# Gate statistics in two steps, the batch-norm chain inside the edge pass, and the first value product ahead of the short group

## The chip, the cores and the metric

The kernel runs on one core of a Trainium2 chip. The metric is device time in microseconds (us) for one execution, as the median of several runs. The engines are TensorE (PE; its weight loads are PEld), VectorE (DVE), ScalarE (ACT), GpSimd (POOL) and SyncE (SP, which issues most DMAs). Each has its own instruction stream, and they meet only at semaphores and, between two blocks of the program, at a barrier of all five.

## The reference, cut to what matters

A graph layer (20,000 edges, 625 nodes, 256 features) and then a mixture of eight experts. The change concerns the graph layer only, and in it the point where the gate's batch norm, which needs all the edges, stands between two passes over them:

```python
h = jnp.concatenate([x[dst], x[src], edge_attr], axis=1)
gate = sigmoid(_bn(silu(h @ W1f + b1f) @ W2f + b2f, g_int, beta_int))   # _bn: mean and variance over all edges
msg = gate * (silu(h @ W1m + b1m) @ W2m + b2m)
agg = segment_sum(msg, dst, num_segments=N)
return relu(x + _bn(agg, g_bn, beta_bn))
```

## The kernel before

The edges are cut into 40 groups: 39 of 512 edges and a last, short one of 32. The kernel has four blocks, with a barrier of all engines between each and the next: tables of node rows, the **edge pass**, the **message pass**, and the node update with the experts. In a product of fp32 data each operand is split into a high and a low part, and three products are summed (`PASSES`), so one 128x512 output over 256 features takes 6 matmuls of 512 columns, and the two halves of the features 12.

The **edge pass** takes the 40 groups in order, four of them to an iteration. For each group PE transposes the edge attributes into the banks `p_eaT`, runs the first layer into four banks (`first_layer`, `add_rows`), and the second layer of the gate into `p_z` (`second_layer`). ACT applies silu to the first layer, keeps the value half of it (`hv_st`), and copies the gate's raw values to `zg_st` (`copy_gates`). DVE makes the low parts and takes the statistics of the raw gates (`gate_statistics`, a bn_stats of 6 numbers per half and group, kept in `gate_stats`). SP stores `hv_st` and `zg_st` to HBM and loads the next attributes; in the last four groups it already loads the first four groups of the next pass into `hv` and `gate`. At the end of the pass ACT and POOL split the first two groups of `hv` (`hidden_hi` on ACT, `split_hidden` on POOL) into `hvT`.

The **message pass** starts, behind the barrier, with the batch norm: on DVE two bn_aggr over the statistics of all 40 groups (240 numbers per half), eps, and, after ACT's square root, the reciprocal and three small operations to the scale `tmp[:, 1]` and the bias `tmp[:, 3]`. The semaphore `chain` links these steps, `std2_ok` the square root and `bn_ok` the end. ACT loads the table of the square root with a dummy operation on `warm`, takes the square root, loads the table of the sigmoid, and computes the gates (`sigmoid`). Beside this, PE runs the value product of group 0 into `p_v`, 12 matmuls. DVE then clears `zeros`, copies it to `zeros_r`, reads which of the node tiles the group touches into registers (`flags`), and multiplies value by gate (`message`, to `msgT`). PE clears the sums `p_agg` with three matmuls of `zeros_r`. From there on, in each of the 40 steps, PE transposes the message into `p_msg`, runs the value product of the **next** group, and adds the messages of this group to the nodes (`p_agg`) with one-hot matrices.

All orders are written out by hand; each engine takes its instructions strictly in the order of its own function, and waits at the semaphores shown.

## Time and profile before

| What | Value |
|---|---|
| Median of 3 runs (lowest to highest) | 829.6 us (827.94 to 832.77) |
| The profiled execution: its time | 828.19 us |
| The profiled execution: span from first to last instruction | 826.4 us |
| Mean granted clock of TensorE over the span | 0.971 |
| PE busy / DVE / ACT / POOL | 94% / 63% / 55% / 54% |

Times in rows are from the start of the span; between the span and the execution's time lie 1.8 us. In the profile's slices PE is busy at nine tenths or more from the second twentieth of the span to its end, but for a few short stretches. One of these is the seam between the edge pass and the message pass, at 484 us, and all that the change moves lies within some 20 us around it. A busy PE is not a PE at full speed: the granted clock of TensorE (PEclk, 1.00 is 2.4 GHz and 0.50 is 1.2 GHz) has to be read beside it.

### The profile page before, as it was taken

The numbers are of one execution on the slowest core, as the hardware profiler recorded it, in microseconds if no ns is written. First come the engines' busy times: TensorE is split into PE (matmuls) and PEld (weight loads), VectorE is DVE, ScalarE is ACT, GpSimd is POOL, SyncE is SP. The second block draws the span as 40 slices with busy tenths as digits, with TensorE's granted clock in tenths as the row PEclk, the third lists the DMA queues.
The fourth block names the chain that finished last, engine by engine and source line by source line (L and its number), as shares of the span: only waits on it lengthen the run. The fifth ranks groups of instructions, "written<-read, shape, count | busy, mean of one in ns | idle before, by whom it ended". The sixth has DMA issues, their size and how long they took to land. (4 is left out here: it accounts for less than half of the span.)

```text
span 826.4 us, 14461 instructions
## 1 busy us (share of the span) xinstructions
PE 780.1 (94%) x4531; PEld 674.6 (82%) x4532; DVE 519.1 (63%) x897; ACT 450.7 (55%) x794; POOL 448.8 (54%) x381
## 2 busy tenths in 40 slices
PE   4869999999999999999999989999999994999998
PEld 3658888888888888888888878888888883899998
DVE  3346666566666565666655557778788877656664
ACT  2424555444555555455555467776767671747561
POOL 1377777777777777777777135555444461200000
PEclk9889999999999999999999989999999995999999
DMA  6779999999999999999999956666656642003101
GB/s 178 220 231 327 348 337 334 326 343 336 337 332 339 328 328 334 329 346 331 329 339 332 337 214 223 241 216 211 228 204 221 203 131 102 1 27 102 51 25 32
DMA packets 66430, 201.47 MB, mean 244 GB/s; under 512 B 9826, under 2 KB 17554, under 8 KB 66402
## 3 DMA queue, kind: packets, MB, share of 16 engines
q1 hardware_dynamic: 40266, 118.12, 40.5%
q0 software_dynamic: 25024, 81.94, 29.9%
q10 hardware_dynamic: 1112, 1.06, 0.5%
q8 instruction: 16, 0.26, 0.1%
q14 instruction: 12, 0.10, 0.0%
HBM read 155.93 MB, written 45.14 MB: 243 GB/s over the span
## 5 line engine op out<-in xcount | busy, mean ns | idle before, releaser
L119 POOL DMA_INDIRECT pre<-table_dst,idx x157 | 173.4, 1104 | 49.4 <-issue 47.5
L436 POOL DMA_INDIRECT from_src<-table_src,idx x157 | 156.3, 995 | 53.1 <-issue 47.0
L355 POOL TENSOR_TENSOR hvT_lo<-hv,hvT_hi 128x1024 fp32r<-128x1024 f32 x40 | 99.1, 2478 | 115.4 <-ACT hvT_hi L350 115.4
L567 PE MATMUL p_h<-eaT_hi,w_hi 128*128 128x512 f32 (+1 forms) x320 | 136.4, 426 | 1.5 <-DVE eaT_lo L492 1.5
L516 DVE TENSOR_TENSOR pre<-pre,from_src 128x512 f32<-128x512 f32 (+1 forms) x157 | 99.5, 694 | 50.2 <-DMA from_src<-table_src,idx 50.0
L567 PE MATMUL p_h<-eaT_hi,w_lo 128*128 128x512 f32 (+1 forms) x320 | 126.4, 395 | 0.0
L567 PE MATMUL p_h<-eaT_lo,w_hi 128*128 128x512 f32 (+1 forms) x320 | 126.1, 394 | 0.0
L530 DVE TENSOR_TENSOR h_lo<-h_full,h_hi 128x512 fp32r<-128x512 f32 (+1 forms) x80 | 54.4, 680 | 99.7 <-ACT h_full L471 99.5
L576 PEld LDWEIGHTS p_h<-ident,pre 128*128 128x128 f32 x628 | 79.5, 143 | 29.3 <-DVE pre L516 8.2
L576 PE MATMUL p_h<-ident,pre 128*128 128x128 f32 x628 | 96.3, 277 | 6.9 <-DVE pre L516 6.8
L470 ACT ACTIVATE h_hi<-p_h 128x512 fp32r<-128x512 f32 (+1 forms) x80 | 47.1, 589 | 95.8 <-PE p_h L576 95.8
L478 ACT ACTIVATE hv_st<-p_h 128x512 f32<-128x512 f32 (+1 forms) x80 | 47.1, 591 | 73.7 <-PE p_h L576 73.7
L457 ACT COPY zg_st<-p_z 128x512 f32<-128x512 f32 (+1 forms) x80 | 46.2, 578 | 62.0 <-PE p_z L589 62.0
L498 DVE BATCH_NORM_STATS2 gate_stats<-zg_st 128x512 f32 (+2 forms) x80 | 53.8, 678 | 34.0 <-ACT zg_st L457 33.8
L567 PEld LDWEIGHTS p_h<-eaT_hi,w_lo 128*128 128x128 f32 x320 | 61.0, 191 | 14.4
L768 DVE SCALAR_TENSOR_TENSOR msgT<-p_v,vecs,gate 128x512 f32<-128x512 f32 (+1 forms) x80 | 56.6, 735 | 24.0 <-ACT gate L704 15.1
L567 PEld LDWEIGHTS p_h<-eaT_hi,w_hi 128*128 128x128 f32 x320 | 61.0, 191 | 10.6 <-issue 1.9
L822 PE MATMUL p_v<-hvT_hi,w2v_hi 128*128 128x512 f32 (+1 forms) x160 | 67.0, 418 | 2.2 <-POOL hvT_lo L355 2.2
L567 PEld LDWEIGHTS p_h<-eaT_lo,w_hi 128*128 128x128 f32 x320 | 61.3, 192 | 8.9
L589 PE MATMUL p_z<-h_hi,w2g_hi 128*128 128x512 f32 (+1 forms) x160 | 66.1, 413 | 0.3 <-DVE h_lo L530 0.3
L822 PE MATMUL p_v<-hvT_lo,w2v_hi 128*128 128x512 f32 (+1 forms) x160 | 63.6, 397 | 0.0
L822 PE MATMUL p_v<-hvT_hi,w2v_lo 128*128 128x512 f32 (+1 forms) x160 | 63.4, 396 | 0.0
(211 smaller groups left out, 1684.6 us busy)
## 6 DMA issues: line engine op xcount, KB each, us to landing
h_val<-hv_st SPq DMA_DIRECT2D x40, 512.0 KB, 4.6
z_gate<-zg_st SPq DMA_DIRECT2D x40, 512.0 KB, 7.7
hv<-h_val SPq DMA_DIRECT2D x40, 512.0 KB, 4.4
gate<-z_gate SPq DMA_DIRECT2D x40, 512.0 KB, 3.3
ea<-in_edge_attr_dram SPq DMA_DIRECT2D x39, 512.0 KB, 7.0
raw<-in_L_ffn_W_dram SPq DMA_DIRECT2D x16, 512.0 KB, 4.7
pre<-table_dst,idx POOLq DMA_INDIRECT x157, 6.3
from_src<-table_src,idx POOLq DMA_INDIRECT x157, 6.7
```

The lines of the kernel that those rows point to most:

```text
L119: pool.indirect_dma_start(pre[b][0:n, t, :], None, table_dst, bass.IndirectOffsetOnAxis(ap=idx[b][0:n, t:t + 1], axis=0)).then_inc(got_dst ...
L355: nc.gpsimd.tensor_tensor(hvT_hl[b % 2][1][:], hv[b][:], hvT_hl[b % 2][0][:], ALU.subtract).then_inc(hv_lo, 1)
L436: pool.indirect_dma_start(from_src[b][0:n, t, :], None, table_src, bass.IndirectOffsetOnAxis(ap=idx[b][0:n, T + t:T + t + 1], axis=0)).the ...
L470: nc.scalar.activation(h_hl[0][:, k, 0:w], p_h1[k][:, 0:w], ACT.Silu)
L498: nc.vector.bn_stats(gate_stats[:, j, bass.ds(g * 6, 6)], zg_st[par][:, j, 0:w]).then_inc(zg_stats, 1)
L516: nc.vector.tensor_tensor(pre[b][0:n, t, :], pre[b][0:n, t, :], from_src[b][0:n, t, :], ALU.add).then_inc(summed_ok, 1)
L530: nc.vector.tensor_tensor(h_hl[1][:, k, 0:w], h_full[k][:, 0:w], h_hl[0][:, k, 0:w], ALU.subtract).then_inc(h_lo_ok, 1)
L567: nc.tensor.matmul(p_h1[c][:, 0:w], w1_hl[wp][:, k, c * P:(c + 1) * P], eaT_hl[b % 2][dp][:, k, 0:w], start=n == 0, stop=False)
L576: last = nc.tensor.matmul(p_h1[c][:, t * TE:t * TE + n], pre[b][0:n, t, c * P:(c + 1) * P], ident[0:n, 0:n], start=False, stop=t == len(ro ...
L589: last = nc.tensor.matmul(p_z[j][:, 0:w], w2g_hl[wp][:, k, j * P:(j + 1) * P], h_hl[dp][:, k, 0:w], start=n == 0, stop=n == 5)
L768: nc.vector.scalar_tensor_tensor(out=msgT[:, j, 0:w], in0=p_v[j][:, 0:w], scalar=vecs[:, 3, j:j + 1], in1=gate[b][:, j, 0:w], op0=ALU.add, ...
L822: last = nc.tensor.matmul(p_v[j][:, 0:w], w2v_hl[wp][:, k, j * P:(j + 1) * P], hvT_hl[par][dp][:, k, 0:w], start=n == 0, stop=n == 5)
```

## The change

Three things are moved.

- **Statistics in two steps.** In the last four groups, behind the row sums of the short group, DVE aggregates the statistics of groups 0 to 18 and 19 to 37 apart (`join_statistics`: four bn_aggr of 114 numbers) and writes the two results back into the slot of group 37, as if they were one bn_stats. The last aggregation then reads 18 numbers per half and not 240.
- **Scale and bias at the end of the edge pass.** The whole chain, with the square root on ACT, now stands at the end of the edge pass's block, ahead of the barrier. ACT loads the table of the square root there, and then with a second dummy operation (`warm2`, cleared once by POOL at the start) the table of the sigmoid.
- **First value product ahead of the short group.** PE's value product of group 0 stands behind the second layer of group 38 and ahead of the short group 39. It goes to the banks `p_eaT` (renamed `p_tr`), which the message pass uses as `p_msg`; `message` reads it there for group 0. For it ACT splits `hv` of groups 0 and 1 right behind the high parts of group 39's attributes.

```diff
@@ the shared part, ahead of the edge pass @@
+        mv = sb(whole, "mv", [P, KF, 2])
+        tmp = sb(whole, "tmp", [P, 4, KF])
+        part_mv = sb(whole, "part_mv", [P, KF, 2, 2])
+        p_eaT = [ps(t_mem, f"p_tr{b}", [P, 512]) for b in range(KF)]
+        def value_layer(pe, p_v, g, par, w=G):
+            pe.wait_ge(hv_lo, g + 1)
...
@@ edge pass, scalar @@
+                        if last and b == 2:
+                            for n in range(2):
+                                hidden_hi(act, 0, n)
...
                     groups(act, step)
-                    for b in range(2):
-                        hidden_hi(act, 0, b)
                     copy_gates(NG - 1, NQUAD - 1, 3, w=LAST)
+                    nc.scalar.activation(warm[:], warm[:], ACT.Sqrt)
+                    act.wait_ge(chain, 2)
+                    nc.scalar.activation(tmp[:, 0, :], tmp[:, 0, :], ACT.Sqrt).then_inc(std2_ok, 1)
+                    nc.scalar.activation(warm2[:], warm2[:], ACT.Sigmoid)
@@ edge pass, vector @@
+                        if last and b == 2:
+                            join_statistics()
...
+                    def join_statistics():
+                        half = (NF - 1) // 2
+                        dve.wait_ge(zg_stats, KF * (NF - 1))
+                        for j in range(KF):
+                            for h in range(2):
+                                nc.vector.bn_aggr(part_mv[:, j, h, :], gate_stats[
+                                    :, j, h * half * 6:(h + 1) * half * 6]).then_inc(part_ok, 1)
+                        joined = gate_stats[:, :, (NF - 2) * 6:(NF - 1) * 6].rearrange("p k (h c) -> p k h c", c=3)
+                        dve.wait_ge(part_ok, 2 * KF)
+                        nc.vector.memset(joined[:, :, :, 0], float(half * G)).then_inc(part_ok, 1)
+                        nc.vector.tensor_copy(joined[:, :, :, 1], part_mv[:, :, :, 0]).then_inc(part_ok, 1)
+                        nc.vector.tensor_scalar(joined[:, :, :, 2], part_mv[:, :, :, 1], float(half * G), None,
+                                                ALU.mult).then_inc(part_ok, 1)
...
                     gate_statistics(NG - 1, 1, LAST)
+                    for j in range(KF):
+                        last = nc.vector.bn_aggr(mv[:, j, :], gate_stats[:, j, (NF - 2) * 6:NG * 6])
...
@@ edge pass, tensor @@
                         second_layer(g, w)
+                        if last and b == 2:
+                            pe.wait_ge(eaT_lo, KF * NG)
+                            value_layer(pe, p_eaT, 0, 0)
@@ message pass, scalar @@
-                    nc.scalar.activation(warm[:], warm[:], ACT.Sqrt)
-                    act.wait_ge(chain, 2)
-                    nc.scalar.activation(tmp[:, 0, :], tmp[:, 0, :], ACT.Sqrt).then_inc(std2_ok, 1)
                     act.wait_ge(bn_ok, 1)
                     sigmoid(0, 0)
@@ message pass, vector @@
-                    for j in range(KF):
-                        last = nc.vector.bn_aggr(mv[:, j, :], gate_stats[:, j, :])
...
                     nc.vector.memset(zeros[:], 0.0).then_inc(zero_ok, 1)
...
                     for j in range(KF):
-                        message(j, 0, 0)
+                        message(j, 0, 0, banks=p_eaT)
@@ message pass, tensor @@
-                    second_layer(0, 0)
-
                     pe.wait_ge(zero_ok, 2)
```

PE, at the seam, before: the last matmuls of the short group, the two branches of the block's end with the barrier, and the value product of group 0 (the names of semaphores stand in brackets).

```order
L589 MATMUL p_z<-h_lo,w2g_hi 128x32
L589 MATMUL p_z<-h_hi,w2g_lo 128x32
L386 UNCONDITIONAL_BRANCH
L811 UNCONDITIONAL_BRANCH [waits barrier_Pool_Activation_PE_DVE_SP_release]
L822 MATMUL p_v<-hvT_hi,w2v_hi 128x512 [waits hv_lo]
L822 MATMUL p_v<-hvT_lo,w2v_hi 128x512
L822 MATMUL p_v<-hvT_hi,w2v_lo 128x512
```

Nine more matmuls of this kind follow there, and then the clearing of the sums. PE now, at the end of the edge pass's block, where nothing but the clearing of the sums and the transposes of the message stands behind the barrier.

```order
L652 MATMUL p_z<-h_hi,w2g_lo 128x32
L407 UNCONDITIONAL_BRANCH
L854 UNCONDITIONAL_BRANCH [waits barrier_Pool_Activation_PE_DVE_SP_release]
L882 MATMUL p_agg<-zeros_r 125x512 [waits zero_ok]
L882 MATMUL p_agg<-zeros_r 125x512 x2
L864 MATMUL p_tr<-ident,msgT 128x128 [waits msgT_ok,active_in]
```

The 12 matmuls have left this place; they stand between the second layer of group 38 (512 columns) and the first layer of the short group (32 columns), as `p_tr<-hvT,w2v`.

ACT at the same seam, before: the split of the first two groups, the copies of the short group's gates, the barrier, and the tables.

```order
L350 CAST hvT_hi<-hv 128x1024 [waits hv_in0]
L350 CAST hvT_hi<-hv 128x1024 [waits hv_in1]
L457 COPY zg_st<-p_z 128x32 [waits zg_stats,zg_stored1,zg_psum] x2
L386 UNCONDITIONAL_BRANCH
L699 UNCONDITIONAL_BRANCH [waits barrier_Pool_Activation_PE_DVE_SP_release]
L727 ACT_TABLE_LOAD
L727 ACTIVATE warm<-warm 125x1
L729 ACTIVATE tmp<-tmp 128x2 [waits chain]
L704 ACT_TABLE_LOAD [waits gate_in0]
L704 ACTIVATE gate<-gate,tmp 128x512 [waits bn_ok]
```

Here the barrier stands ahead of both tables. ACT now, at the same place.

```order
L478 COPY zg_st<-p_z 128x32 [waits zg_stats,zg_stored1,zg_psum] x2
L508 ACT_TABLE_LOAD
L508 ACTIVATE warm<-warm 125x1
L510 ACTIVATE tmp<-tmp 128x2 [waits chain]
L511 ACT_TABLE_LOAD
L511 ACTIVATE warm<-warm 125x1
L407 UNCONDITIONAL_BRANCH
L763 UNCONDITIONAL_BRANCH [waits barrier_Pool_Activation_PE_DVE_SP_release]
L768 ACTIVATE gate<-gate,tmp 128x512 [waits gate_in0,bn_ok]
```

The two casts are gone from ahead of the copies, both table loads and a second dummy operation have come ahead of the barrier, and the barrier now stands between the tables and the gates.

DVE behind the row sums of the short group, now (before, the bn_stats of group 38 follows the row sums at once).

```order
L542 TENSOR_TENSOR pre<-pre,from_src 32x512 [waits got_src3,got_dst3]
L577 BN_AGGR part_mv<-gate_stats 128x2 [waits zg_stats]
L577 BN_AGGR part_mv<-gate_stats 128x2 x3
L581 MEMSET gate_stats 128x2x2 [waits part_ok]
L582 COPY gate_stats<-part_mv 128x2x2
L583 TENSOR_SCALAR gate_stats<-part_mv 128x2x2
L524 BN_STATS gate_stats<-zg_st 128x6 [waits zg_copied] x2
```

Seven operations have come between the row sums and the statistics of group 38. On DVE, too, the barrier now stands behind the chain and ahead of the clearing of `zeros`, the registers and the first message.

## Rows read from the trace of the kernel before

**Rows 1.** Instructions by time, PE, end of edge pass: start, length, engine, line, operation

```profile
475.84 0.48 PE L589 MATMUL p_z<-h_hi,w2g_hi 128*128 128x512 f32 x1
...
478.70 0.18 PE L567 MATMUL p_h<-eaT_hi,w_hi 128*128 128x32 f32 x1
...
483.63 0.26 PE L589 MATMUL p_z<-h_hi,w2g_lo 128*128 128x32 f32 x1
```

**Rows 2.** The same view, ACT and DVE at the seam; brackets: idle before, and releaser

```profile
484.46 0.28 ACT L457 COPY zg_st<-p_z 128x32 f32<-128x32 f32 x2
...
484.68 0.29 DVE L498 BATCH_NORM_STATS2 gate_stats<-zg_st 128x6 f32<-128x32 f32 x2 [3.58 <-ACT zg_st L457]
...
485.60 1.28 ACT L727 ACT_TABLE_LOAD   x1 [0.86 <-PEq L386]
...
485.64 2.33 DVE L741 BATCH_NORM_AGGREGATE mv<-gate_stats 128x2 f32<-128x240 f32 x2 [0.67 <-PEq L386]
...
488.01 0.39 DVE L744 TENSOR_SCALAR tmp<-mv 128x2 f32<-128x2 f32 x1
...
488.43 0.20 ACT L729 ACTIVATE tmp<-tmp 128x2 f32<-128x2 f32 x1 [1.34 <-DVE tmp L744]
...
488.65 1.28 ACT L704 ACT_TABLE_LOAD   x1
...
489.48 0.48 DVE L757 MEMSET zeros<- 125x512 f32 x1
...
489.95 1.52 ACT L704 ACTIVATE gate<-gate,tmp 128x512 f32<-128x512 f32 x2
...
489.99 0.43 DVE L759 CAST zeros_r<-zeros 125x512 fp32r<-125x512 f32 x1
...
491.06 1.41 DVE L768 SCALAR_TENSOR_TENSOR msgT<-p_v,vecs,gate 128x512 f32<-128x512 f32 x2 [0.64 <-ACT gate L704]
```

**Rows 3.** The same view, PE behind the barrier

```profile
486.10 0.80 PE L822 MATMUL p_v<-hvT_hi,w2v_hi 128*128 128x512 f32 x1 [2.21 <-POOL hvT_lo L355]
...
491.21 0.87 PE L853 MATMUL p_agg<-zeros_r 125*125 125x512 f32 x3
...
491.96 1.23 PE L833 MATMUL p_msg<-ident,msgT 128*128 128x128 f32 x8
...
492.94 0.51 PE L822 MATMUL p_v<-hvT_hi,w2v_hi 128*128 128x512 f32 x1
```

**Rows 4.** Stretches of 1 us: busy PE, PEld, DVE, ACT, POOL; granted clock; DMA share, GB/s

```profile
484.00:485.00 1.00, 0.00 (x0) 0.00 (x0) 0.29 (x2) 0.74 (x3) 1.00 (x1) 0.57 0.87 356
...
490.00:491.00 1.00, 1.00 (x4) 0.71 (x4) 0.42 (x1) 1.00 (x2) 0.00 (x0) 0.52 0.51 205
...
686.00:687.00 1.00, 1.00 (x5) 1.00 (x6) 0.23 (x2) 1.00 (x1) 0.17 (x1) 0.50 0.00 0
```

**Rows 5.** Instructions by time, the next seam, from message pass to node update

```profile
682.90 1.64 PE L857 MATMUL p_agg<-zeros_r 125*125 125x512 f32 x3
...
685.19 0.41 DVE L809 COPY agg<-p_agg 125x256 f32<-125x256 f32 x1
...
685.95 1.28 ACT L953 ACT_TABLE_LOAD   x1 [0.79 <-PEq L656]
...
686.00 1.90 PE L1209 MATMUL p_h<-ident,agg 125*128 125x125 f32 x8 [1.45 <-PEq L656]
...
688.92 0.33 DVE L1036 BATCH_NORM_AGGREGATE bn_mv<-bn_st 128x2 f32<-128x12 f32 x2
```

**Rows 6.** Instructions by time, POOL and DVE, the last two groups and a message step

```profile
473.93 0.67 DVE L516 TENSOR_TENSOR pre<-pre,from_src 32x512 f32<-32x512 f32 x1
...
478.13 0.70 DVE L498 BATCH_NORM_STATS2 gate_stats<-zg_st 128x6 f32<-128x512 f32 x1 [3.53 <-ACT zg_st L457]
...
483.70 4.67 POOL L355 TENSOR_TENSOR hvT_lo<-hv,hvT_hi 128x1024 fp32r<-128x1024 f32 x2 [24.27 <-ACT hvT_hi L350]
...
499.85 1.57 DVE L768 SCALAR_TENSOR_TENSOR msgT<-p_v,vecs,gate 128x512 f32<-128x512 f32 x2 [0.51 <-issue]
```

More of the change, by code:

```diff
@@ L366, in groups @@
                 step(NQUAD - 1, b, last=True)
+        mv = sb(whole, "mv", [P, KF, 2])
+        tmp = sb(whole, "tmp", [P, 4, KF])
+        part_mv = sb(whole, "part_mv", [P, KF, 2, 2])
+        chain, std2_ok, bn_ok, v_psum, part_ok = sems(whole, "chain", "std2_ok", "bn_ok", "v_psum", "part_ok")
+        t_mem = ExitStack()
+        p_eaT = [ps(t_mem, f"p_tr{b}", [P, 512]) for b in range(KF)]
+        def value_layer(pe, p_v, g, par, w=G):
+            pe.wait_ge(hv_lo, g + 1)
+            for j in range(KF):
+                n = 0
+                for k in range(KF):
+                    for wp, dp in PASSES:
+                        last = nc.tensor.matmul(p_v[j][:, 0:w], w2v_hl[wp][:, k, j * P:(j + 1) * P],
+                                                hvT_hl[par][dp][:, k, 0:w], start=n == 0, stop=n == 5)
+                        n += 1
+                last.then_inc(v_psum, 1)
         with ExitStack() as s:
@@ L374, in gnn_moe @@
             eaT_hl = [[sb(s, f"eaT{b}_{n}", [P, KF, G], F32R) for n in ("hi", "lo")] for b in range(2)]
-            p_eaT = [ps(s, f"p_eaT{b}", [P, 512]) for b in range(KF)]
             p_h1 = [ps(s, f"p_h1{c}", [P, 512]) for c in range(C)]
@@ L546, in _ @@
                     gate_statistics(NG - 1, 1, LAST)
+                    dve.wait_ge(vec_ok, 1)
+                    dve.wait_ge(zg_stats, KF * NG)
+                    dve.wait_ge(part_ok, 2 * KF + 3)
+                    for j in range(KF):
+                        last = nc.vector.bn_aggr(mv[:, j, :], gate_stats[:, j, (NF - 2) * 6:NG * 6])
+                    last.then_inc(chain, 1)
+                    dve.wait_ge(chain, 1)
+                    nc.vector.tensor_scalar(tmp[:, 0, :], mv[:, :, 1], EPS, None, ALU.add).then_inc(chain, 1)
+                    nc.vector.tensor_tensor(tmp[:, 2, :], mv[:, :, 0], vecs[:, 2, :], ALU.add).then_inc(chain, 1)
+                    dve.wait_ge(chain, 3)
+                    nc.vector.tensor_tensor(tmp[:, 2, :], vecs[:, 2, :], tmp[:, 2, :],
+                                            ALU.subtract).then_inc(chain, 1)
+                    dve.wait_ge(std2_ok, 1)
+                    nc.vector.reciprocal(tmp[:, 1, :], tmp[:, 0, :]).then_inc(chain, 1)
+                    dve.wait_ge(chain, 5)
+                    nc.vector.tensor_tensor(tmp[:, 1, :], tmp[:, 1, :], vecs[:, 0, :], ALU.mult).then_inc(chain, 1)
+                    dve.wait_ge(chain, 6)
+                    nc.vector.tensor_tensor(tmp[:, 3, :], tmp[:, 2, :], tmp[:, 1, :], ALU.mult).then_inc(chain, 1)
+                    dve.wait_ge(chain, 7)
+                    nc.vector.tensor_tensor(tmp[:, 3, :], tmp[:, 3, :], vecs[:, 1, :], ALU.add).then_inc(bn_ok, 1)
                 @block.tensor
@@ L648, in gnn_moe @@
             zeros_r = sb(s, "zeros_r", [TP, F2], F32R)
-            p_msg = [ps(s, f"p_msg{j}", [P, T, P]) for j in range(KF)]
+            p_msg = [bank[:].rearrange("p (t f) -> p t f", t=T) for bank in p_eaT]
             p_v = [ps(s, f"p_v{j}", [P, 512]) for j in range(KF)]
             p_agg = [ps(s, f"p_agg{n}", [TP, 2, F]) for n in range((NT + 1) // 2)]
-            (chain, std2_ok, bn_ok, zero_ok, gate_ok, v_psum, msgT_ok, msg_psum,
+            (zero_ok, gate_ok, msgT_ok, msg_psum,
              msg_hi, msg_lo, onehot_free, summed, agg_ok) = sems(
-                s, "chain", "std2_ok", "bn_ok", "zero_ok", "gate_ok", "v_psum", "msgT_ok",
+                s, "zero_ok", "gate_ok", "msgT_ok",
                 "msg_psum", "msg_hi", "msg_lo", "onehot_free", "summed", "agg_ok")
@@ L762, in _, with message @@
                     flags = [dve.alloc_register(f"dve_active{n}") for n in range(NT)]
[L764 removed]
+                    def message(j, g, b, w=G, banks=p_v):
                         dve.wait_ge(v_psum, KF * g + j + 1)
                         dve.wait_ge(gate_ok, KF * g + j + 1)
[L768 removed]
+                        nc.vector.scalar_tensor_tensor(out=msgT[:, j, 0:w], in0=banks[j][:, 0:w],
                                                        scalar=vecs[:, 3, j:j + 1], in1=gate[b][:, j, 0:w],
@@ L813, in _ @@
                     flags = [pe.alloc_register(f"pe_active{n}") for n in range(NT)]
-                    def second_layer(g, par, w=G):
-                        pe.wait_ge(hv_lo, g + 1)
-                        for j in range(KF):
-                            n = 0
-                            for k in range(KF):
-                                for wp, dp in PASSES:
-                                    last = nc.tensor.matmul(p_v[j][:, 0:w], w2v_hl[wp][:, k, j * P:(j + 1) * P],
-                                                            hvT_hl[par][dp][:, k, 0:w], start=n == 0, stop=n == 5)
-                                    n += 1
-                            last.then_inc(v_psum, 1)
                     def step(i, b, first=False, last=False):
@@ L836, in step @@
                         if not (last and b == 3):
-                            second_layer(g + 1, (b + 1) % 2, LAST if last and b == 2 else G)
+                            value_layer(pe, p_v, g + 1, (b + 1) % 2, LAST if last and b == 2 else G)
                         pe.load(flags, active[:, bass.ds(g * NT, NT)])
```

23 lines of the change are left out of this document (3 added, 20 removed).

## The prediction

> **What bounds the kernel now.** The page first: PE is busy nearly throughout, so a change far from a gap in PE's work must shorten that work, and this one removes no matmul. The reader is to look for the seam between the edge pass and the message pass in the list of instructions by time, one engine after another. PE ends the short group at 483.63 + 0.26 = 483.89 us [rows 1], stands still until 486.10, and then runs the value product of group 0, 12 matmuls, until the clearing of the sums starts at 491.21 [rows 3]: 5.11 us. Twelve matmuls of the same shape in the edge pass take 478.70 - 475.84 = 2.86 us [rows 1]. The difference is the clock: granted 0.57 in the microsecond from 484 (so it fell to 0.50 some 0.14 us into it), and 0.52 in that from 490 (so it rose at about 490.96) [rows 4]. Beside the slow product runs the other chain [rows 2]: copy of the gates, barrier, the two long bn_aggr (2.33 us), square root, sigmoid table, gates at 489.95, first message at 491.06. The transposes of that message start at 491.96 and the value product of group 1 at 492.94 [rows 3]. From here PE sets the pace of 40 steps. So **the measure of the change is when, and at which clock, the product of group 1 runs**; the work behind it is the same, and a delay there has no slack to vanish in.
>
> It matters that the two chains are level: PE is through with the product about when the message is ready. Half speed in the first product therefore costs little today, and a shorter product alone brings little.
>
> **The value product moves.** PE does 12 matmuls more ahead of the short group, at the full clock: +2.86 us for everything that waits for that group. Its operands are there: POOL is idle for 24.27 us before its first split at 483.70 [rows 6], and with ACT's casts right behind the attributes of group 39 the two splits (4.67 us together) can begin some 4 us before PE gets there. I cost that at nothing; if POOL is late, it would be by less than one split, 2.3 us, and PE would wait that much. The short group's end becomes 483.89 + 2.86 = 486.75.
>
> **Statistics in two steps.** Removed from the path: 2.33 us of bn_aggr [rows 2]. Added to the path: two bn_aggr of 18 numbers, near the two of 12 that take 0.33 us together [rows 5]. Added off it: four of 114 numbers, by the line through 0.17 us (12 numbers) and 1.17 us (240) about 0.6 us each, 2.5 us together, and three small operations, 0.6 us by three at 0.2. DVE is free from 474.60 to 478.13 [rows 6], so 3.1 us fit. If they took as long as the long ones (4.8 us), the statistics of group 38 would be 2 us late, and nobody waits for those until the final aggregation. Zero, then, either way.
>
> **Scale and bias ahead of the barrier.** Now the chain from the new end of PE, 486.75. ACT copies the short gates: 0.04 us to start and 0.19 us for the second copy (the pair is 0.28) [rows 2], so 486.98. The table of the square root, 1.28 us, can only start here, since the program holds it behind the copies; before, it ran under the bn_aggr. Dummy operation 0.20, square root 0.20, sigmoid table 1.28, dummy 0.20, with some 0.08 us between them: 490.22. DVE is not the later one: two bn_stats 0.29, bn_aggr 0.33, eps 0.39 [rows 2, 5] end near 488.1, and the square root can't start before 488.5. The rest of DVE's chain lies under the sigmoid table.
>
> Then the **barrier**, which now stands between the tables and the gates, with ACT the last to arrive. Its price is bounded by two seams: 0.35 us at the next one (copy ends at 685.60, ACT starts at 685.95) [rows 5] and 0.67 us here (DVE's idle time) [rows 2]. I take 0.5: 490.7. Before, it lay ahead of the chain, so it is not a new cost by itself, but **what stands behind it on DVE is**: clearing and copying the zeros (489.48 to 490.42, 0.94 us) and the reading of the registers, 0.64 us before the first message today and 0.51 in a later step [rows 2, 6]. Before, these lay beside ACT's table and gates; now the gates need only 0.8 us and DVE 0.94 + 0.5. First message: 490.7 + 1.44 = 492.14, against 491.06: **+1.1 us**. Bounds from the barrier and the registers (0.29 to 0.64, the lower since today's wait was partly for the gate): +0.7 to +1.4.
>
> **The clock.** PE has now nothing to do from 486.75 to about 491.65, where the zeros are ready. Before, the clock had fallen within 0.3 us of the end of the short group [rows 1, 4], and here the gap is longer than the 2.2 us before, so I take it as fallen. The first product used to bring it back, at no cost. Now the clearing, the transposes and the product of group 1 must do that, on the path. Clearing three banks at the low clock takes 1.64 us [rows 5] instead of 0.87, so the transposes start at about 493.2 (the message, at +0.90 us, would allow 493.04). Eight transposes at the low clock take about 1.75 us to the next operation (1.90 with the last one's end) [rows 4, 5], against 492.94 - 491.96 = 0.98. The product of group 1 starts at about 494.95: +2.0 us. The clock comes back, if it takes as long from PE's restart as before (486.10 to 490.96, 4.86 us), at about 496.5; until then 1.55 us pass at half speed, a loss of 0.8. Together **+2.8 us**. If the clock is back just when the product starts, +2.0; if the 4.86 us count from the transposes, when PE's work is dense, 3.1 us pass at half speed: +3.6.
>
> Of the other queues: SP passes its waits behind the barrier some 3 us later, but the groups it loads there are used four steps on. POOL's list of node numbers (0.67 us, behind the barrier as before) ends before DVE's zeros. POOL's extra clearing of one column at the start of the kernel is hidden by the loads there.
>
> **The sum.** 828.19 us (the profiled execution: its span of 826.4 and 1.8 around it) + 2.8 = 831.0. The median of the runs shown is 829.6, 1.4 above the profiled one, so I forecast 829.6 + 2.8 = **832.4 us**, 0.34% above before. A measurement of this kernel can tell about 0.5% from no change, 4.1 us; by that the forecast is "the same".
>
> **Rivals.**
>
> *The clock stays up across the gap.* Then clearing (0.87) ends at 492.5, before the message is ready, the transposes start at 493.04 and the product at 494.0: +1.1 us, 830.7. Against it speaks the fall right after the short group [rows 4]. Even with the barrier at 0.35 and the registers at 0.29 it is +0.7. I find no mechanism that makes the kernel faster: the 2.25 us saved in the first product and the 2 us in bn_aggr lay beside each other, while 2.86 us on PE and a table come on the path one behind the other.
>
> *The clock falls inside the short group* (slower, over 0.5%). The fall at 484.14 came after 5.2 us of matmuls of 32 columns and only 0.25 us of idleness, so the small matmuls may have brought it down, not the idle time. They are paced by their weight loads, and at half the clock the rest of the group could take up to twice as long. From the point where it falls more than 1.35 us of work before the group's end, the total passes 4.15 us; with the fall in its middle it is 2.8 + 2.6 = +5.4, 835.0. Against it: before, all of the group ran at the full clock, and it now has dense work ahead of it.
>
> *Each change of table costs more than its row* (slower, over 0.5%). Two changes of table now stand bare on ACT, and if ACT had to run empty ahead of each, the path would grow. The rows speak against it: the square root ends at 488.63 and the table starts at 488.65, ends at 489.93, and the gate starts at 489.95 [rows 2]. So 1.28 us is all, and the row decides. The Trainium skill, page "ScalarE: Activation LUTs", section "What ACT_TABLE_LOAD costs", says that each change of set costs a load of about 1.28 us and a drain of about 1.38 us, some 2.66 us in all; the load agrees with the row, the drain shows in no row here. By that page the forecast would be an estimated 2 x 1.38 = 2.8 us later, +5.6 us, 835.2. From the rows alone I bound such an emptying by ACT's longest idle time before a table, 0.86 us [rows 2], twice: +4.5 us, 834.1.
>
> **How the numbers follow.** Forecast (+2.0 to +3.6): 0.66. Clock stays up (830.7): 0.12. Clock falls inside the short group (835.0): 0.12. Tables dearer (834.1): 0.06. Something that no row shows, such as the place of code or buffers: 0.04, as likely a gain as a loss. Faster by over 0.5% then has 0.03, slower 0.21 (both slow rivals, and a little of the forecast's upper end with the scatter of the runs), the same 0.76. The range goes from the low rival with the runs' lower scatter, 830.7 - 1.7 = 829.0, and a little of the registers' bound, to 828.6; at the top from the short-group rival at 835.0 with 1 us for scatter to 836.0.
>
> **What the profile will show.** Right: the p_tr product of group 0 at about 0.23 us a matmul ahead of the short group, with no wait for POOL; the table of the square root right behind the copies; the gap of PE of about 4.9 us; zeros, registers, message about 1.5 us behind the barrier; the granted clock at 0.50 in the clearing and in the first transposes; the product of group 1 about 2 us later than before against the start of the span, and the end of the message pass about 2.8 us later. Wrong: if the first message comes earlier than 491 us (then the barrier or a table is hidden where I put it on the path), if the clock in the gap stays at 1.00, or if the steps behind absorb the delay.

## The result and the profile after

| What | Before | After |
|---|---|---|
| Median (20 runs each) | 830.75 us | 833.79 us |
| Ratio, 95% interval | | 1.0033 [1.0017, 1.0049] |
| The profiled execution: time, span | 828.19, 826.4 us | 834.2, 832.2 us |
| Mean granted clock of TensorE | 0.971 | 0.967 |

By the ratio the change costs 0.33%, which is 2.7 us, with an interval of 1.4 to 4.1 us (0.0017 and 0.0049 x 830.75); that excludes no change at all and lies inside the 0.5% that was called "the same". The medians themselves are 3.04 us apart. The forecast was +2.8 us. All ratios here are of fast executions: three of 992 to 1570 us, two of the kernel before and one of e2, are left out.

The rows below answer to [rows 1 to 3]: instructions by time, kernel after, PE (start, length, engine, line, operation; in brackets idle time before, and who ended it).

```profile
479.24 0.39 PE L386 MATMUL p_tr<-hvT_hi,w2v_hi 128*128 128x512 f32 x1
...
482.04 0.18 PE L630 MATMUL p_h<-eaT_hi,w_hi 128*128 128x32 f32 x1
...
487.78 0.38 PE L652 MATMUL p_z<-h_hi,w2g_lo 128*128 128x32 f32 x1
...
492.99 1.65 PE L882 MATMUL p_agg<-zeros_r 125*125 125x512 f32 x3 [4.84 <-DVE zeros_r L802]
...
494.46 1.94 PE L864 MATMUL p_tr<-ident,msgT 128*128 128x128 f32 x8
...
496.05 0.61 PE L386 MATMUL p_v<-hvT_hi,w2v_hi 128*128 128x512 f32 x1
...
499.06 1.11 PE L876 MATMUL p_agg<-msg,onehot 128*125 128x256 f32 x8
...
689.33 1.90 PE L1239 MATMUL p_h<-ident,agg 125*128 125x125 f32 x8 [1.46 <-PEq L720]
```

The value product fills 479.24 to 482.04 with no wait for POOL's splits, and the short group ends at 488.16. PE then has nothing to do for 4.84 us, and the product of group 1 starts at 496.05. ACT, DVE and POOL in the same stretch of after (the last line of PE belongs to the next seam):

```profile
488.19 0.19 ACT L478 COPY zg_st<-p_z 128x32 f32<-128x32 f32 x1 [1.09 <-PE p_z L652]
488.39 1.28 ACT L508 ACT_TABLE_LOAD   x1
...
489.80 0.19 ACT L510 ACTIVATE tmp<-tmp 128x2 f32<-128x2 f32 x1
490.00 1.28 ACT L511 ACT_TABLE_LOAD   x1
491.29 0.20 ACT L511 ACTIVATE warm<-warm 125x1 f32<-125x1 f32 x1
491.89 1.52 ACT L768 ACTIVATE gate<-gate,tmp 128x512 f32<-128x512 f32 x2 [0.39 <-PEq L407]
```

```profile
475.10 2.23 DVE L577 BATCH_NORM_AGGREGATE part_mv<-gate_stats 128x2 f32<-128x114 f32 x4
...
477.45 2.39 DVE L583 TENSOR_SCALAR gate_stats<-part_mv 128x4 f32<-128x4 f32 x1
...
488.69 0.33 DVE L594 BATCH_NORM_AGGREGATE mv<-gate_stats 128x2 f32<-128x18 f32 x2
...
491.99 0.48 DVE L800 MEMSET zeros<- 125x512 f32 x1 [1.23 <-PEq L407]
492.51 0.43 DVE L802 CAST zeros_r<-zeros 125x512 fp32r<-125x512 f32 x1
493.56 1.41 DVE L811 SCALAR_TENSOR_TENSOR msgT<-p_tr,vecs,gate 128x512 f32<-128x512 f32 x2 [0.62 <-ACT gate L768]
494.89 2.43 DVE L822 TENSOR_TENSOR onehot<-node_id,idx_num 128x500 fp32r<-128x500 f32 x1
```

```profile
474.85 4.96 POOL L357 TENSOR_TENSOR hvT_lo<-hv,hvT_hi 128x1024 fp32r<-128x1024 f32 x2 [15.62 <-ACT hvT_hi L352]
491.84 0.66 POOL L746 IOTA node_id<- 128x625 f32 x1 [12.03 <-POOLq L407]
494.43 2.36 POOL L357 TENSOR_TENSOR hvT_lo<-hv,hvT_hi 128x1024 fp32r<-128x1024 f32 x1 [1.93 <-ACT hvT_hi L352]
```

The tables follow the copies, ACT is the last at the barrier, and the first message comes 5.40 us after the short group's end. Now the granted clock (stretches of 1 us; busy PE, PEld, DVE, ACT, POOL; granted clock; DMA share, GB/s), to be held against [rows 4]:

```profile
486.00:487.00 1.00, 1.00 (x8) 1.00 (x7) 0.00 (x0) 0.12 (x2) 0.00 (x0) 0.55 0.15 57
...
496.00:497.00 1.00, 1.00 (x6) 0.86 (x5) 1.00 (x1) 0.73 (x3) 0.79 (x1) 0.83 0.80 246
```

It fell at about 486.10, **inside** the short group, while PE was fully busy, and came back at about 496.34. The last nine small matmuls stand 0.21 us apart where those before stood 0.11.

**The legs of the seam.** All comparisons below use one measure: from the first 512-column matmul of group 38's second layer to the first one-hot matmul of step 0, cut into legs. A: to the first matmul of the short group; B: the short group; C: from its end to the first message; D: to the product of group 1; E: from there to the first sums. Behind it nothing changes: from the first sums to the transposes of the next seam it is 686.00 - 495.85 = 190.15 us before [rows 5] and 689.33 - 499.06 = 190.27 after. "Low" is how long the clock stayed at 0.50. The second traces of before and after are e10 and e9; they and e11 are single executions and have no ratio.

| Trace | A | B | C | D | E | Seam | Low | Time against before |
|---|---|---|---|---|---|---|---|---|
| forecast | 5.72 | 5.19 | 5.39 | 2.81 | 3.7 | 22.8 | | 1.0034 |
| before | 2.86 | 5.19 | 7.17 | 1.88 | 2.91 | 20.01 | 6.8 | |
| before, second trace | 2.86 | 7.17 | 6.58 | 1.87 | 2.88 | 21.36 | 10.2 | |
| after | 5.68 | 6.12 | 5.40 | 2.49 | 3.01 | 22.70 | 10.2 | 1.0033 [1.0017, 1.0049] |
| after, second trace | 5.67 | 6.92 | 5.42 | 2.49 | 3.70 | 24.20 | 13.7 | |
| e1 value product alone | 5.68 | 5.33 | 6.32 | 2.48 | 3.35 | 23.16 | 10.2 | 1.0054 [1.0032, 1.0075] |
| e2 chain alone | 2.88 | 6.42 | 6.65 | 3.15 | 2.88 | 21.98 | 10.2 | 1.0019 [0.9996, 1.0043] |
| e3 two-step statistics alone | 2.88 | 5.64 | 6.72 | 1.87 | 2.89 | 20.00 | 6.8 | 0.9992 [0.9971, 1.0014] |
| e4 the same, split early | 2.88 | 6.46 | 5.10 | 1.88 | 2.87 | 19.19 | 6.8 | 0.9988 [0.9970, 1.0007] |
| e5 after, repeated filler | 5.68 | 5.65 | 5.77 | 2.50 | 3.28 | 22.88 | 10.2 | 1.0037 [1.0017, 1.0057] |
| e6 after, zeros early | 5.68 | 7.21 | 5.36 | 2.49 | 4.90 | 25.64 | 17.1 | 1.0036 [1.0013, 1.0060] |
| e7 product behind short group | 2.88 | 6.98 | 4.08 | 2.82 | 4.37 | 21.13 | 6.8 | 0.9983 [0.9961, 1.0005] |
| e8 after, mixed filler | 5.68 | 5.19 | 5.63 | 2.23 | 3.96 | 22.69 | 3.4 + 3.4 | 1.0046 [1.0019, 1.0073] |
| e11 after, one dummy less | 5.68 | 7.29 | 5.26 | 2.49 | 3.32 | 24.04 | 13.7 | |
| e12 as e6, ids later | 5.67 | 5.32 | 4.68 | 2.49 | 4.09 | 22.25 | 10.2 | 1.0035 [1.0010, 1.0061] |

B and E hang on where in the short group the clock falls, and differ between two executions of one program. A, C and D repeat within 0.03 us in after. In before C is 7.17 and 6.58 us: in the first trace ACT is still at its casts when the short group ends, in the second, where the group is longer, it is through with them. The seams of two single traces of one kernel differ by 1.35 us (before) and 1.50 us (after), so a smaller difference between two variants says little by itself.

### The profile page after: what moved, and what is told of

It reads as the page before. It is cut to its first block and busy times, and to the rows that moved or that the text cites. A ratio compares the mean times of both kernels' runs of the same rounds, so it can differ in the third digit from the quotient of the medians.

```text
span 832.2 us, 14472 instructions
## 1 busy us (share of the span) xinstructions
PE 782.2 (94%) x4531; PEld 677.2 (81%) x4532; DVE 522.3 (63%) x904; ACT 450.6 (54%) x795; POOL 447.5 (54%) x382
## 5 line engine op out<-in xcount | busy, mean ns | idle before, releaser
L120 POOL DMA_INDIRECT pre<-table_dst,idx x157 | 166.3, 1059 | 49.4 <-issue 47.5
L457 POOL DMA_INDIRECT from_src<-table_src,idx x157 | 162.4, 1034 | 52.8 <-issue 47.5
L386 PE MATMUL p_v<-hvT_hi,w2v_hi 128*128 128x512 f32 (+1 forms) x156 | 64.9, 416 | 0.0
L652 PE MATMUL p_z<-h_hi,w2g_lo 128*128 128x512 f32 (+1 forms) x160 | 63.2, 395 | 0.0
L652 PE MATMUL p_z<-h_lo,w2g_hi 128*128 128x512 f32 (+1 forms) x160 | 63.1, 394 | 0.0
```

What stands on the lines that cost most here:

```text
L120: pool.indirect_dma_start(pre[b][0:n, t, :], None, table_dst, bass.IndirectOffsetOnAxis(ap=idx[b][0:n, t:t + 1], axis=0)).then_inc(got_dst ...
L386: last = nc.tensor.matmul(p_v[j][:, 0:w], w2v_hl[wp][:, k, j * P:(j + 1) * P], hvT_hl[par][dp][:, k, 0:w], start=n == 0, stop=n == 5)
L457: pool.indirect_dma_start(from_src[b][0:n, t, :], None, table_src, bass.IndirectOffsetOnAxis(ap=idx[b][0:n, T + t:T + t + 1], axis=0)).the ...
L652: last = nc.tensor.matmul(p_z[j][:, 0:w], w2g_hl[wp][:, k, j * P:(j + 1) * P], h_hl[dp][:, k, 0:w], start=n == 0, stop=n == 5)
```

## The experiments: each part alone

**e1, the value product alone.** Chain and long bn_aggr go back behind the barrier.

```diff
-                            join_statistics()
...
+                        last = nc.vector.bn_aggr(mv[:, j, :], gate_stats[:, j, :])
...
```

> The value product of group 0 stands ahead of the short group (with ACT's casts ahead of it), and the statistics stay as before: one aggregation of 240 numbers, behind the barrier. Measure: the seam, from the first 512-column matmul of group 38's second layer to the first one-hot matmul of step 0; 20.0 us before, 22.7 after the whole change. My theory (2.86 us more ahead of the short group, and then a restart at the low clock on the path): first message some 2.2 us later than before, seam about 23.7 us, +3.7. Rival A (the statistics moved ahead of the barrier cost it, the product is harmless): seam 20.0 to 20.5. Rival B (the low clock at the restart is hidden by waits): seam about 22.2, only the product and the later message.

Measured: seam 23.16 us, 1.0054: nearest to the forecast's account, and the highest of all ratios, though its interval overlaps that of after. Twelve matmuls ahead of the short group (A: +2.82) buy little. C is 0.85 us shorter than in the first trace of before, but that comes with the early split (ACT's casts no longer stand ahead of its copies, and POOL is done before the chain), which e4 has without the product. The second trace of before speaks to the size: against its 21.36 the loss is 1.8, against the first 3.15.

**e2, the chain alone.** The value product goes back behind the barrier.

```diff
-                            value_layer(pe, p_eaT, 0, 0)
...
+                    value_layer(pe, p_v, 0, 0)
```

> The statistics in two steps, scale, bias and both tables stand ahead of the barrier, as in the change, but the value product of group 0 runs behind the barrier as before. My theory: the barrier, which now waits for the two tables, holds PE until about 4 us after the short group, against 2.2 us before; the product then runs at the low clock as before, so the seam becomes 20.0 + 1.9 = about 21.9 us. Rival A (the chain ahead of the barrier is the good half of the change, because the first message could start 1.8 us earlier): seam about 18.2. Rival B (the two costs simply add, and the chain is all of it): 22.7.

Measured: 21.98 us, the number that was expected. The barrier, which now waits for two tables, holds PE:

```profile
488.68 0.77 PE L386 MATMUL p_v<-hvT_hi,w2v_hi 128*128 128x512 f32 x1 [3.71 <-PEq L407]
```

Its 3.71 us of idle time compare with 2.21 in [rows 3]. The sum came about otherwise than expected, though: against the first trace of before, 1.23 of the 1.97 us lie in B, where the clock fell early, C is 0.52 us shorter and D 1.27 longer; against the second trace the seam is only 0.6 us longer. What the trace does show is that the chain ahead of the barrier holds PE as long as the product stands behind it.

**e3, the two-step statistics alone.** The kernel before, with `join_statistics` and a last bn_aggr of 18 numbers.

> The kernel before with the statistics in two steps alone: the last aggregation, still behind the barrier, reads 18 numbers and not 240, which takes 2 us out of DVE's chain. My theory (PE's value product at the low clock ends level with that chain): the first message is ready earlier, but PE clears the sums and starts the transposes when it did; seam 20.0 us, at most 0.3 shorter. Rival (the long aggregation is on the path): seam 18.0 to 18.8, the 1.2 us to the table or all 2 us.

Measured: 20.00 us and 0.9992, the numbers expected, but not for the reason given: the first message is not ready earlier. From the seam's start it comes after 15.24 us (A + B + C), 15.22 before. The bn_aggr takes 2 us less, as in after, and the chain gains nothing. DVE and POOL of this trace:

```profile
488.03 0.33 DVE L778 BATCH_NORM_AGGREGATE mv<-gate_stats 128x2 f32<-128x18 f32 x2 [0.75 <-PEq L407]
488.40 2.32 DVE L781 TENSOR_SCALAR tmp<-mv 128x2 f32<-128x2 f32 x1
```

```profile
486.01 4.68 POOL L357 TENSOR_TENSOR hvT_lo<-hv,hvT_hi 128x1024 fp32r<-128x1024 f32 x2 [23.74 <-ACT hvT_hi L352]
```

The eps operation on two numbers per partition, 0.39 us in [rows 2], takes 2.32 us and ends just as POOL's second split ends (486.01 + 4.68 = 490.69). What the statistics save, DVE spends waiting beside POOL.

**e4, as e3, with ACT's split ahead of the short group**, so that POOL is done before the chain.

```diff
+                        if last and b == 2:
+                            for n in range(2):
+                                hidden_hi(act, 0, n)
...
```

> As the one before, and ACT's and POOL's split of groups 0 and 1 as early as in the change, so that PE's value product of group 0 need not wait for POOL behind the barrier, and ACT's copies of the short gates for the casts. No other part of the change. My theory (PE and the chain are level, so both must move): product about 0.9 us earlier, seam 19.2 us, 0.7 to 0.8 shorter than before. Rival (PE is not on the path): no shorter than the kernel with the two-step statistics alone.

Measured: 19.19 us, as expected. The same eps operation:

```profile
486.92 0.23 DVE L782 TENSOR_SCALAR tmp<-mv 128x2 f32<-128x2 f32 x1
```

C falls from 6.72 to 5.10 us, although here the clock fell early (B 6.46). So it is a side step of the change, the early split, that lets the two-step statistics pay in the chain; the value product then spends more than that. No run has the early split alone. PE's part came otherwise than expected: from the seam's start its product began no earlier (486.48 - 476.01 = 10.47 us, 10.26 before), but it was through earlier (14.62 us, 15.37 before), since the clock, which fell early, was also back early (at 489.30, 13.3 us into the seam, 15.1 before). The timed ratio, 0.9988 [0.9970, 1.0007], does not show a gain.

## The experiments: the clock

**e5, filler in the gap.** After, with eight matmuls behind the short group and two behind the barrier whose results nobody uses.

```diff
+                    for _ in range(8):
+                        nc.tensor.matmul(p_h1[0][:, :], w2v_hl[0][:, 0, 0:P], hvT_hl[0][0][:, 0, :],
+                                         start=True, stop=True)
...
```

> The changed kernel with 10 matmuls more that compute nothing that is used: 8 behind the short group and 2 behind the barrier, where PE is idle for 4.8 us in the changed kernel. They are there for the clock alone. My theory (the restart at the low clock costs about 1 us of the 2.7): the granted clock is back at about the time of the clearing of the sums, some 3 us earlier, the clearing and the transposes take half as long, and the seam is 21.8 us against 22.7. Rival (the low clock is hidden by waits there): 22.7, or more for the extra matmuls.

Measured: 22.88 us, low for 10.2 us, the rival. The windows of 1 us around fall and rise:

```profile
486.00:487.00 1.00, 1.00 (x10) 1.00 (x9) 0.00 (x0) 0.37 (x2) 0.00 (x0) 0.91 0.00 0
...
497.00:498.00 1.00, 1.00 (x5) 0.81 (x5) 1.00 (x3) 1.00 (x3) 0.00 (x0) 0.97 0.97 365
```

The clock fell at 486.82 with PE busy before, at and after that moment. Idleness is therefore not what brought it down here; it fell while the 32-column matmuls ran. The filler itself ends at 491.52 and is the last at the barrier, which adds some 0.35 us to C.

**e8, the same filler with changing operands.**

```diff
...
+                        nc.tensor.matmul(p_h1[n // 6][:, :], w2v_hl[wp][:, k, n // 6 * P:n // 6 * P + P],
+                                         hvT_hl[0][dp][:, k, :], start=True, stop=True)
...
```

> The kernel after, with the same ten filler matmuls as in the run with repeated filler (eight behind the short group, two behind the barrier), but each with another block of the weights and another part of the hidden values, as in the value product. The repeated filler did not shorten the stretch at half clock (10.24 us, as without filler); a real value product at this place ended it 6.8 us after its start. If the sameness of the operands was the reason, the stretch here is 6.8 us, the transposes and the value product of group 1 run at full clock, and the seam is 21.8 to 22.1 us instead of 22.9. Rival: it is the 0.45 us at the barrier and the sparse work behind it (clearing, transposes) that hold the clock down; then the stretch is 10.2 us again and the seam 22.7 to 22.9.

Measured: 22.69 us, the rival's length by neither mechanism:

```profile
485.00:486.00 1.00, 1.00 (x7) 0.91 (x7) 0.39 (x2) 0.50 (x3) 0.00 (x0) 0.76 0.88 352
...
488.00:489.00 1.00, 1.00 (x3) 0.28 (x1) 0.13 (x1) 0.85 (x2) 0.00 (x0) 0.54 0.00 0
...
492.00:493.00 1.00, 0.96 (x6) 0.85 (x7) 1.00 (x2) 0.10 (x1) 1.00 (x1) 0.67 0.36 143
```

The clock came back at 488.92, 3.4 us after its fall, while the filler ran, and fell a second time at 492.34, in the transposes. So the clock was back within the gap once, and was lost again behind the barrier, where PE had little to do. Whether sameness of operands or the place of the fall parted e5 from e8, one trace of each does not settle.

**e9 and e10, second traces of after and before, unchanged.**

> The kernel after, unchanged, for a second trace. If the seam follows from the order of the instructions, it is 22.7 us again within 0.3, with a stretch at half clock of 10.2 us. Rival: the place at which the clock falls differs from one execution to the next; then the fall stands elsewhere in the short group and the seam is somewhere between 21.8 and 25.6 us, the lengths that variants of this kernel have shown.

> The kernel before, unchanged, for a second trace. If the seam follows from the order of the instructions, it is 20.0 us again within 0.3, with a stretch at half clock of 6.8 us. Rival: the clock falls elsewhere in the short group, which makes the seam up to 1.7 us longer.

Measured: 24.20 and 21.36 us; the rival, both times. After's second trace, and then before's:

```profile
483.00:484.00 1.00, 1.00 (x10) 0.93 (x9) 0.19 (x1) 0.34 (x3) 0.00 (x0) 0.98 0.17 66
...
497.00:498.00 1.00, 1.00 (x5) 0.78 (x4) 1.00 (x3) 1.00 (x2) 0.00 (x0) 0.70 1.02 397
```

```profile
487.00:488.00 1.00, 1.00 (x8) 0.91 (x8) 0.19 (x1) 0.28 (x2) 0.00 (x0) 0.85 0.91 246
...
497.00:498.00 1.00, 1.00 (x4) 0.81 (x3) 0.87 (x4) 0.99 (x2) 0.00 (x0) 0.53 0.92 352
```

Counted from the seam's start, the fall came 9.7 and 8.6 us into it in after's two traces, 8.3 and 5.4 us in before's. The Trainium skill, page "TensorE: Matmul & The Clock Gate", Part 1, says that the count of slow matmuls varies from run to run of one kernel; these traces agree, with low stretches of 6.8 and 10.2 us for before, 10.2 and 13.7 us for after. The difference of the kernels survives it in the mean: 23.45 - 20.69 = 2.8 us over two traces each. The four single differences run from 1.34 to 4.19 us, so that traces alone would not carry the size; the timed ratio does.

## The experiments: what stands behind the barrier

**e6, zeros cleared early**, in the edge pass, so that DVE has only the registers behind the barrier.

```diff
+                        if last and b == 0:
+                            nc.vector.memset(zeros[:], 0.0).then_inc(zero_ok, 1)
+                            dve.wait_ge(zero_ok, 1)
+                            nc.vector.tensor_copy(zeros_r[:], zeros[:]).then_inc(zero_ok, 1)
...
```

> The changed kernel with one thing taken from behind the barrier: the clearing of the zeros and their copy, 0.94 us of DVE, stand in the edge pass, in an idle stretch of DVE four groups from the end. My theory (behind the barrier DVE's 0.94 us and its registers are the longer side, the gates the shorter): first message 0.8 us earlier, clearing of the sums right behind the barrier, seam about 21.8 us. Rival (the gates or the barrier itself hold the first message): first message within 0.2 us of the changed kernel's, seam 22.5 to 22.7.

Measured: 25.64 us, and neither theory. Two things came together. The clock fell at 482.86, before even the short group's second layer, and stayed low for 17.1 us (E is the longest of all, B the longest but one). And C stayed at 5.36 us: with 0.94 us of work gone from DVE, the message did not come earlier. The rows of POOL and DVE say why:

```profile
491.32 0.66 POOL L751 IOTA node_id<- 128x625 f32 x1 [13.13 <-POOLq L410]
```

```profile
492.99 1.41 DVE L813 SCALAR_TENSOR_TENSOR msgT<-p_tr,vecs,gate 128x512 f32<-128x512 f32 x2 [2.74 <-ACT gate L773]
```

DVE waits for POOL's list of node numbers before it reads the registers (`ids_ok`, `active_in`, `load`). The list ends at 491.98 and the message starts 1.01 us later. In after the list ends at 491.84 + 0.66 = 492.50, the copy of the zeros starts at 492.51, and the message follows at 493.56: two covers of equal length, and taking away one shows the other.

**e12, as e6, with the wait for the list moved behind the first message.**

```diff
-                    dve.wait_ge(ids_ok, 1)
...
                         message(j, 0, 0, banks=p_eaT)
+                    dve.wait_ge(ids_ok, 1)
```

> The kernel with the zeros cleared early, and with DVE's wait for POOL's list of node numbers moved behind the first message (ahead of the one-hot, which needs it). Clearing the zeros early did not bring the first message forward: it came 5.36 us after the end of the short group, with 5.40 in the kernel after. In that trace the list ended at 491.98 us and the message started 1.01 us later, so if the registers were held by the list, they now start at the barrier: the message comes 4.7 to 4.8 us after the end of the short group, where the gates (first half ready 0.93 us behind the barrier) allow 4.7. Rival: reading the registers as the first work of a block takes 1.6 us by itself; then it is 5.36 us again. The whole time moves by 0.6 us at most, which the comparison can't tell from the zeros-early kernel; where the clock falls in the short group moves the seam by more.

Measured: C is 4.68 us, as expected:

```profile
489.92 1.43 DVE L813 SCALAR_TENSOR_TENSOR msgT<-p_tr,vecs,gate 128x512 f32<-128x512 f32 x2 [2.07 <-ACT gate L773]
```

That is 0.94 us behind the start of ACT's gates (488.98), where the gates bind. The time, 1.0035, does not show it: 0.7 us is less than the comparison can tell.

**e11, without the second dummy of ACT.** The sigmoid table is then loaded behind the barrier.

```diff
-                    nc.scalar.activation(warm2[:], warm2[:], ACT.Sigmoid)
```

> The kernel after without the second dummy operation of ACT, so that the table of the sigmoid is loaded behind the barrier, with the gates. If ACT's chain ahead of the barrier sets the first message, as the prediction has it, the load of 1.28 us moves behind the barrier, the barrier comes 1.2 us sooner (DVE's chain ends 0.7 us before ACT's), the registers and the zeros lie beside the load, and the first message comes 0.6 to 0.9 us sooner against the end of the short group; the seam is 21.9 to 22.5. Rival: the registers behind the barrier take the same 1.65 us wherever they stand, and the gates are as late as before; then the first message and the seam are the same within 0.2.

Measured: C is 5.26 us, 0.15 less than in after: the rival's size, but not its reason. The gates' side of the barrier:

```profile
491.07 1.28 ACT L767 ACT_TABLE_LOAD   x1 [1.21 <-PEq L407]
492.36 1.52 ACT L767 ACTIVATE gate<-gate,tmp 128x512 f32<-128x512 f32 x2
```

ACT, through with the square root at 489.87, stands idle for 1.21 us: now DVE's chain (its last operation starts at 490.49) is the last at the barrier, which comes only 0.7 us sooner (491.07 - 488.03 = 3.04 us behind the short group, 3.73 in after) and not 1.2. Then the table holds the gates, and they, not the registers, hold the message, which starts 0.93 us behind them at 493.29. The sum of the edit was made as if ACT alone set the barrier.

**e7, both hidden.** The value product right behind the short group in the same block, and scale, gates, clearing and first message all ahead of the barrier. The sums and products lie in the banks of the edge pass for it, so that the rows below call the sums p_h.

```diff
                     groups(pe, step)
+                    value_layer(pe, p_eaT, 0, 0)
+                    pe.wait_ge(zero_ok, 2)
...
+                    for j in range(KF):
+                        message(dve, j, 0, 0, banks=p_eaT)
...
```

> What the theory would build: the chain of scale and bias ahead of the barrier as in the change, but the value product behind the short group, where PE is idle, and in the same block, so that no barrier holds it; the zeros cleared early, the sums cleared, the gates of group 0 and its messages computed ahead of the barrier as well. PE's low-clock work then lies under the chain and the chain under PE's work. My theory: seam 18.5 to 19.3 us, 0.7 to 1.5 shorter than before, 0.1 to 0.2% of the time, less than a timing can tell. Rival (any work of PE between short group and barrier delays the barrier and with it the messages): 20.0 or longer.

Measured: seam 21.13 us, the rival, although C is the shortest (4.08) and the low stretch short (6.8). What is late next, DVE and then PE:

```profile
493.66 2.43 DVE L825 TENSOR_TENSOR onehot<-node_id,idx_num 128x500 fp32r<-128x500 f32 x1 [2.06 <-POOL node_id L769]
```

```profile
497.34 1.22 PE L877 MATMUL p_h<-msg,onehot 128*125 128x256 f32 x8 [1.32 <-DVE msg L833]
```

The one-hot waits for the node list behind the barrier, so POOL's next split starts first, and the one-hot takes 2.43 us beside it. PE waits 1.32 us for the message's low part behind that. The timed ratio, 0.9983 [0.9961, 1.0005], is the lowest of all, and its interval still holds 1. No variant is shown to be faster than the kernel before.

## Why the prediction was right, point by point

**Value product.** Forecast +2.86 us on the path; A grew by 2.82. POOL was in time, as assumed: its two splits stood at 474.85 for 4.96 us, and PE took the first operands at 479.24 without a wait. By the timed ratios this is the part that costs: all six kernels that have it lie above 1 with their whole interval, and all four without it have intervals that hold 1. That of e2 reaches 1.0043, so a smaller cost of the chain alone is not ruled out.

**Two-step statistics.** Forecast 0.6 us for each bn_aggr of 114 numbers; four took 2.23 us. Forecast 0.33 for the two of 18 numbers; measured 0.33. A step in it was missed: of the three small operations, one took 2.39 us and not 0.2, since POOL's split ran beside it (477.45 + 2.39 = 479.84; POOL was through at 479.81). Nobody waits for it there, as the text had said of the statistics as a whole. In e3 the same effect eats the whole gain.

**Tables and barrier.** From the short group's end to ACT's last dummy: forecast 3.47, measured 491.49 - 488.16 = 3.33 us. Barrier: forecast 0.5, measured 0.40. No emptying of ACT ahead of a table shows: the load follows 0.01 us behind the end of the square root, 489.80 + 0.19 against 490.00. The rival of dearer tables is out.

**Behind the barrier.** Forecast 1.44 us from the release to the message, measured 493.56 - 491.89 = 1.67. The sum was near, **the step behind it wrong**: it made zeros (0.94) and registers (0.5) one row after the other, and put POOL's list at nothing because it ends before the zeros. e6 and e12 show that the registers take about 1.0 us, start when the list is done, and run beside the copy of the zeros. [rows 2] had it already: the copy starts at 489.99 and the message at 491.06, 1.07 us later. That 1.44 was near is therefore in part luck.

**The clock.** Here one step was wrong and two terms were mis-sized, in opposite directions. The text let the clock fall in the gap, behind the short group, and so left B at its 5.19 us. It fell inside, in 12 of the 14 traces (the others are the first of before, 0.25 us behind the group, and e8, at its very end); in after's first trace B became 6.12 - 5.19 = 0.93 us longer. In return it came back 3.35 us after PE's restart (492.99 to 496.34) where 4.86 were assumed, and E was 3.01 and not 3.7 us; D was 2.49 and not 2.81, since clearing and transposes took 1.47 and 1.59 us. Together 0.93 - 0.7 - 0.32, about -0.1. That they cancel is luck; in the second trace of after they do not, with B 1.73 us longer and E at the 3.7 forecast. The rival "falls inside the short group" named what happened and priced it wrongly: it charged after alone. The second trace of before has the fall at 5.4 us and B at 7.17, so before can pay for it too. The dense work ahead of the group, which the text held against this rival, did not keep the clock up.

**The sum.** Forecast seam 22.8 us against 20.0: +2.8. Measured +2.8 in the mean of two traces each, and 0.0033 x 830.75 = 2.7 us by the times; the rivals' +1.1, +4.5 and +5.4 lie outside the 1.4 to 4.1 of the interval. The forecast median of 832.4 us is 1.4 below the 833.79 measured, most of it because before itself came to 830.75 and not to the 829.6 of its first three runs. The steps behind do not absorb it: 190.15 and 190.27 us.

**The profiled executions alone would have misled.** They differ by 6.0 us, of which the seam is 2.7. In after's trace the clock was also low for 3.4 us at 718.2 and at 820.6 us, in before's once, for 3.0 at 825.5; and the two executions of the kernel before differ by 10.5 us of span, 6.4 of them (482.26 - 475.84) ahead of the seam.

## What to carry to other kernels

Work that moves ahead of a late producer shifts that producer, and everything that starts at its end, by its full length; it is free only where the engine would have stood idle. Before clearing something off a path, look for the second wait that ends at the same moment: two covers of equal length hide each other, and only removing both shows a gain. To judge a change of some us in a long kernel, cut the place into legs, and take a second trace of both kernels before explaining the legs that depend on the clock.

## What the runs showed of the hardware

- **The clock fell while small matmuls ran, without idle time.** In e5 PE was busy throughout when it fell. Short groups of 32 columns took between 5.19 and 7.29 us for the same instructions, the longer the earlier the clock fell in them. A second place shows the same: in the last block twenty matmuls of 8 columns run from 715.20 to 717.54 in after, and the clock falls at 718.21, with PE busy. In 11 of the 14 traces it fell there, 0.3 to 1.1 us behind the last of the twenty; in the first trace of before, in e8 and in e12 it did not.
- **A small DVE operation can last as long as what POOL has left to do.** An operation on four numbers per partition took 2.39 us in after, one on two numbers 2.32 in e3 (0.17 in e1, where POOL stood idle), both ending within 0.1 us of POOL's split. The same effect, small, was already in [rows 2]: 0.39 us for the eps operation, which ended at 488.40, with POOL's split through at 483.70 + 4.67 = 488.37 [rows 6]. The one-hot, 0.67 us alone, took 2.43 in after and e7 and ended 0.53 us behind POOL's split. Not every operation is held: bn_stats and bn_aggr ran inside the same splits at their usual length (the two long bn_aggr 2.33 us in [rows 2] beside a split, 2.33 in e1 without one). Where the one-hot started first it took 0.67 us, and the split 2.66 to 2.82 in place of 2.36 to 2.48. The Trainium skill, page "GPSIMD Engine Reference", section "Specifications", says that POOL shares its SBUF interfaces with VectorE and contends with instructions with two SBUF inputs or in a 2-port mode. The one-hot has two such inputs and agrees; whether the small operations are of the other kind no row shows. That the wait lasts for the rest of POOL's instruction is read from the rows.
